# A threshold search moved from a stage of its own into the steps of a 16-head attention, with one branch at the end

### What is the reference?

```python
def step(carry, _):
    xc, active, history, done = carry
    h = relu(einsum('btc,fc->btf', xc, Wm) * active[:, None, :])
    x_new = einsum('btf,cf->btc', h, Wp)
    pooled = x_new.mean(axis=1)
    ck = relu(pooled @ Wc1.T) @ Wc2.T                 # 32 x 1536
    new_mask = topk_mask(softmax(ck), 512)
    combined = clip(history + new_mask, 0, 1)
    novelty = (combined - history).sum(axis=1).mean() / 512
    done_next = done | (novelty < 0.7)
    return where(done, xc, x_new), where(done, active, new_mask), where(done, history, combined), done_next
# three steps from active = history = first 512 channels, done = False
x = x + xattn(...)
x = x + ffn(layernorm(x))
x = x + attention16(layernorm(x), ctx, ctx, mask)
x = x + mla16(rmsnorm(layernorm(x))) ... ; then moe
```

### What was edited?

After FFN step 1 the kernel goes straight to the first 16-head attention, as if `done` were true. Ahead of its steps a block computes the logits, one count for the sign, and splits each key into a high and a low number. The search then has 2 times 8 rounds; a round takes two attention steps, its three trials are ScalarE passes of Sign with a running sum, its total one TensorE product, its digit two places in the VectorE order. Ties, selection and novelty are computed in the first and the last group of the mixture of experts. At the end the flag is loaded, and if it is 0 all is computed again from the FFN on, with the old routing. Constants of the attentions (bias copies, masks, zeroed V and ONE) are made once, by GpSimd in the FFN step; the joined weights of the second attention are made in the setup of the first.

```diff
+        l0_ffn(nc, "ffn", psum, X, X2, X3, *moments_of, ident, ones, ffn_weights, router, shared, True)
+        attention16(nc, "l1", True, psum, X2, X2, *moments_of, ident, ident_bf, cols, l1_weights, mla_weights, shared, ctxT_in, None,
+                    router, search)
...
+        flag = nc.values_load(router["done"][0:1, 0:1], min_val=0, max_val=1)
+        with nc.If(flag == 0):
+            nc.all_engine_barrier()
+            l0_ffn(nc, "ffn_again", psum, X, X2, X3, *moments_of, ident, ones, ffn_weights, router, shared, False)
...
+            @block.gpsimd
+            def _(pool):
                 inverse_roots(pool, rstd, scales[1][:, 0, :], scales[2], slice(GB, B)).then_inc(all_scales, 1)
+                if constants:
+                    constants(pool, router, shared, zeroed, selected)
...
+def run_round_steps(eng, body):
+    for n in range(-2, 4):
+        body(n, n % 2, n // 2)
+    with eng.Fori(0, ROUNDS - 2) as i:
+        body(2 * i + 4, 0, i + 2)
+        body(2 * i + 5, 1, i + 2)
+    for n in range(2 * ROUNDS, 2 * ROUNDS + 2):
+        body(n, n % 2, n // 2)
+    with eng.Fori(0, B // 2 - 3 - ROUNDS) as i:
+        body(2 * i + 2 * ROUNDS + 2, 0, i + ROUNDS + 1)
+        body(2 * i + 2 * ROUNDS + 3, 1, i + ROUNDS + 1)
+    for n in range(B - 4, B + 2):
+        body(n, n % 2, n // 2)
...
+                def total_trials(k, n):
+                    if round_there(k):
+                        wait(pe, tried, k + 1)
+                        wait(pe, out_scaled, n + 1)
+                        pe.matmul(psum[:, 6, 3 * P:3 * P + 12], router["same_entry"][:, :],
+                                  search["count"][:, :].unsqueeze(2).broadcast_to([P, 3, 4]), start=True, stop=True).then_inc(totalled, 1)
+
+                def body(n, par, k):
                     turn_group(n - 1, 1 - par, 3)
                     turn_input(n + 1)
+                    if router and par == 0:
+                        total_trials(k - 1, n - 2)
                     project(n - 2)
...
+                def try_number(k, d):
+                    if round_there(k):
+                        if d == 0:
+                            wait(act, trials_ready, k)
+                        c = act.activation(search["tried"][:, d, :], search["key"][:, :], ACT.Sign, bias=search["bias"][:, d:d + 1],
+                                           scale=search["per_unit"][:, :], accum_out=search["count"][:, d:d + 1])
+                        if d == 2:
+                            c.then_inc(tried, 1)
+
+                def body(n, par, k):
                     copy_q(n + 1)
                     copy_group(act.copy, act, n - 1, 2)
                     copy_k(n + 1, 1 - par)
                     exp_b(n, par)
+                    if router and par == 1:
+                        try_number(k, 1)
                     copy_group(act.copy, act, n, 0)
+                    if router and par == 1:
+                        try_number(k, 2)
                     exp_a(n + 1, 1 - par)
+                    if router and par == 0:
+                        try_number(k, 0)
...
+                def next_trials(k):
+                    if round_there(k):
+                        t = search
+                        wait(dve, trials_ready, k)
+                        wait(dve, digit_read, k + 1)
+                        dve.tensor_scalar(t["bias"][:, :], t["offsets"][:, :], t["below4"][:, :], t["digit4"][:, :], ALU.add, ALU.subtract)
+                        dve.tensor_scalar(t["per_unit"][:, :], t["per_unit"][:, :], 4.0, None, ALU.mult)
+                        i = dve.tensor_scalar(t["below4"][:, :], t["below4"][:, :], t["digit4"][:, :], 4.0, ALU.subtract, ALU.mult)
+                        if isinstance(k, int) and k == ROUNDS - 1:
+                            i.then_inc(halved, 1)
+                            second_half()
+                        else:
+                            i.then_inc(trials_ready, 1)
...
+                def body(n, par, k):
                     copy_input(dve, n + 1)
                     copy_group(dve.tensor_copy, dve, n - 1, 3)
+                    if router and par == 0:
+                        read_digit(k - 1, n - 2)
                     add_projection(n - 2)
                     max_b(n, par)
                     take_stats(n - 2)
+                    if router and par == 0:
+                        next_trials(k - 1)
                     shift_b(n, par)
```

More of the change, by code:

```diff
@@ L89, in mega_kernel @@
         psum = ctx.enter_context(nc.psum_tensor("psum", [P, 8, 512], F32))
[L91 to L114, removed]
+        l0_attention(nc, psum, X, stats6, mean, rstd, mhalf, small, ident, ident_bf, ones, cols,
+                     later_weights, x_in, cols_in, ctx_in, keep_in, lnow_in, lnob_in, wq0_in, wkv0_in, wo0_in)
@@ new lines, in mega_kernel @@
+        pooledT = sb("pooledT", [D, B])
+        router = dict(same_entry=sb("same_entry", [P, P]), earlier=sb("earlier", [P, P]), history=sb("history", [P, Q4]),
+                      maskT=sb("maskT", [P, 3, P]), done=sb("done", [P, 1], I32), wc1=ffn_weights["wc1"], wc2=ffn_weights["wc2"],
+                      pooledT=pooledT)
+        search = search_tiles(sb)
+        shared = dict(V=[sb(f"V{i}", [P, 4 * (P + 8)]) for i in range(2)], ONE=sb("ONE", [P, 4 * (32 + 8)]),
+                      own_rows=sb("own_rows", [P, 16]), row_pairs=sb("row_pairs", [P, 2, 4]), own_slots=sb("own_slots", [P, 4]),
+                      l1_bias=sb("l1_bias", [P, 4, C], BF16), mla_bias=sb("mla_bias", [P, 4, P], BF16), l1_mask=l1_weights["mask"],
+                      wdkvT=sb("wdkvT", [LAT, D]), joined=sb("joined", [D, 2, D]))
@@ L117, in inverse_roots @@
+        nc.end_all_ifs()
 def inverse_roots(pool, out, of, mhalf, some):
@@ L767, in _ @@
                 def _(dve):
+                    if not first_only:
+                        for b in range(B):
+                            dve.bn_stats(stats6[:, b, :], X[:, b, :]).then_inc(x_stats, 1)
+                        dve.wait_ge(x_stats, B)
                     moments(dve, stats6, mean, small, moments_step)
@@ L798, in _ @@
[L798 to L805, removed]
+                    pool.wait_ge(powed, 1)
@@ new lines, in l0_ffn @@
+        constants = make_constants if first_only else None
+        ffn_step(nc, phase, psum, bufs, X, X, X2, XN, stats6, mean, (rstd, small, mhalf), wm, wp, None, pooledT, ident, None, 1,
+                 constants, router, shared)
+        if not first_only:
+            route(nc, phase, psum, pooledT, wc1, wc2, same_entry, earlier, history, maskT, done, ident, ones, None, 1)
+            for step in (2, 3):
+                ffn_step(nc, phase, psum, bufs, XN, X, X2, XN, stats6, None, None, wm, wp, maskT, pooledT, ident, done, step)
+                if step == 2:
+                    route(nc, phase, psum, pooledT, wc1, wc2, same_entry, earlier, history, maskT, done, ident, ones, done, step)
@@ new lines, in make_constants @@
+def make_constants(pool, router, shared, zeroed, selected):
+    same_entry, earlier = router["same_entry"], router["earlier"]
+    own_rows, pairs, own_slots, ONE, bias = (shared[k] for k in ("own_rows", "row_pairs", "own_slots", "ONE", "mla_bias"))
+    pool.memset(same_entry[:, :], 0.0).then_inc(zeroed, 1)
+    pool.memset(earlier[:, :], 0.0).then_inc(zeroed, 1)
+    pool.memset(own_rows[:, :], 1.0).then_inc(zeroed, 1)
+    pool.memset(bias[:, 0, :], 0.0).then_inc(zeroed, 1)
+    pool.memset(ONE[:, :], 0.0).then_inc(zeroed, 1)
+    for q in range(2):
+        pool.memset(shared["V"][q][:, :], 0.0)
+    pool.wait_ge(zeroed, 5)
+    for slot in range(4):
+        pool.memset(ONE[:, slot * 40:slot * 40 + 8], 1.0)
+    n = 0
+    pool.affine_select(out=bias[:, 0, :], in_=bias[:, 0, :], compare_op=ALU.is_ge, fill=-1e9, base=0,
+                       pattern=[[-1, P]], channel_multiplier=1).then_inc(selected, 1)
+    pool.affine_select(out=own_rows[:, :], in_=own_rows[:, :], compare_op=ALU.is_ge, fill=0.0, base=0,
+                       pattern=[[-8, 16]], channel_multiplier=1).then_inc(selected, 1)
+    n = 2
+    pool.wait_ge(selected, n)
+    pool.affine_select(out=own_rows[:, :], in_=own_rows[:, :], compare_op=ALU.is_ge, fill=0.0, base=7,
+                       pattern=[[8, 16]], channel_multiplier=-1).then_inc(selected, 1)
+    n += 1
+    for q in range(4):
+        pool.wait_ge(selected, n)
+        v = same_entry[:, :].rearrange("p (a c) -> p a c", a=4)
+        pool.affine_select(out=v, in_=v, compare_op=ALU.not_equal, fill=1.0, base=-32 * q,
+                           pattern=[[0, 4], [-1, 32]], channel_multiplier=1).then_inc(selected, 1)
+        n += 1
+        if q < 3:
+            later, pattern = earlier[:, 32 * (q + 1):], [[-1, 32]]
+            if q < 2:
+                later = later.rearrange("p (a c) -> p a c", a=3 - q)
+                pattern = [[0, 3 - q], [-1, 32]]
+            pool.affine_select(out=later, in_=later, compare_op=ALU.not_equal, fill=1.0, base=-32 * q,
```

(139 more changed lines are left out.)

164 lines of the change are left out of this document (88 added, 76 removed).

### What does the profiler show before the change?

The page is one execution under the profiler, slowest core; times in us unless marked ns, Lnnn a source line. Parts: engine busy times, 40 slices in busy tenths (PEclk is TensorE's granted clock), DMA queues, the critical chain, the costliest instruction groups (busy, mean ns, idle before and its releaser), DMA issues. The chain is left out here.

```text
span 1403.6 us, 38151 instructions
## 1 busy us (share of the span) xinstructions
PE 1232.4 (88%) x13722; PEld 882.8 (63%) x13722; DVE 964.3 (69%) x2172; ACT 764.4 (54%) x2005; POOL 568.8 (41%) x582
## 2 busy tenths in 40 slices
PE   1799999999999949811499999869999979999998
PEld 0466666666666634311388888748888867777775
DVE  5467767676767745676399999859999983443332
ACT  1587887878788722200266666536666643333332
POOL 3586656666565640000332222163333323433333
PEclk9899999999999989955599999969999998999999
DMA  8000000000000000000000000010000000000000
GB/s 211 6 2 1 0 0 0 0 0 0 0 0 0 1 1 0 0 0 1 11 12 9 9 10 9 4 61 2 0 0 0 0 3 1 11 14 7 7 7 16
DMA packets 22736, 14.65 MB, mean 10 GB/s; under 512 B 6378, under 2 KB 21610, under 8 KB 22540
## 3 DMA queue, kind: packets, MB, share of 16 engines
q1 hardware_dynamic: 22520, 13.75, 3.7%
q10 hardware_dynamic: 148, 0.01, 0.0%
HBM read 11.66 MB, written 2.10 MB: 10 GB/s over the span
## 5 line engine op out<-in xcount | busy, mean ns | idle before, releaser
L684 POOL TENSOR_TENSOR r_norm<-ssm,mhalf 128x24 f32<-128x24 f32 x32 | 134.8, 4212 | 162.1 <-DVE ssm L589 162.1
L1744 ACT ACTIVATE hid<-psum 128x512 f32<-128x512 f32 x128 | 76.3, 597 | 136.7 <-PE psum L1692 136.7
L527 ACT ACTIVATE l_probs<-psum,l_n_max 128x248 f32<-128x248 f32 x256 | 117.0, 480 | 57.5 <-DVE l_n_max L607 57.5
L1805 DVE TENSOR_TENSOR prod<-psum,combine 128x512 f32<-128x512 f32 x64 | 44.3, 692 | 144.0 <-PE psum L1702 143.7
L1836 POOL TENSOR_TENSOR acc<-acc,prod 128x512 f32<-128x512 f32 x64 | 81.1, 1268 | 147.1 <-DVE prod L1805 147.1
L1702 PEld LDWEIGHTS psum<-w,hid 128*128 128x128 f32 x1024 | 123.1, 192 | 26.8 <-issue 26.8
L1702 PE MATMUL psum<-w,hid 128*128 128x128 f32 x1024 | 123.4, 275 | 0.0
L1692 PE MATMUL psum<-moe_hT,w 128*128 128x512 f32 x256 | 122.2, 605 | 0.0
L1565 POOL TENSOR_TENSOR l_QX<-l_qT,l_own_slots 128x512 f32<-128x512 f32 x32 | 33.3, 1040 | 147.6 <-ACT l_qT L1440 147.6
L691 POOL TENSOR_TENSOR qkn<-qk,r_norm 128x1536 f32<-128x1536 f32 x32 | 88.3, 2761 | 2.5
L1565 POOL TENSOR_TENSOR mla_QX<-mla_qT,mla_own_slots 128x512 f32<-128x512 f32 x32 | 33.3, 1040 | 135.4 <-ACT mla_qT L1440 135.4
(11 more groups left out here) (309 smaller groups left out, 3387.8 us busy)
## 6 DMA issues: line engine op xcount, KB each, us to landing
X<-x_in SPq DMA_DIRECT2D x8, 256.0 KB, 5.0
out_dram<-acc SPq DMA_DIRECT2D x32, 64.0 KB, 1.5
CT<-ctx_in SPq DMA_DIRECT2D x8, 240.0 KB, 6.2
l_cT<-ctxT_in SPq DMA_DIRECT2D x32, 60.0 KB, 1.8
w<-w_in SPq DMA_DIRECT2D x1, 1024.0 KB, 5.1
wm<-wm_in SPq DMA_DIRECT2D x1, 768.0 KB, 4.2
wp<-wp_in SPq DMA_DIRECT2D x1, 768.0 KB, 6.7
wkv<-wkv_in SPq DMA_DIRECT2D x1, 512.0 KB, 5.3
```

Of the source, the lines that this page charges most:

```text
L527: e = act.activation(probs[u][:, h, :], psum[:, 2 * u + h // 2, (h % 2) * K:(h % 2 + 1) * K], ACT.Exp, bias=n_max[u][:, h:h + 1], accum_ou ...
L684: pool.tensor_tensor(r_norm[:, :], ssm[:, :], mhalf[:, 0:3 * H], ALU.pow).then_inc(s["norm_inverted"], 1)
L1744: act.activation(hid[i % RING][:, :], psum[:, 2 + i % BANKS, :], ACT.Silu).then_inc(activated[i], 1)
```

### How long did it take before?

| | |
|---|---|
| time, median of 3 | 1404.56 us |
| profiled execution: time, span | 1405.34 us, 1403.6 us |
| mean granted TensorE clock | 0.937 |
| PE busy | 1232.4 us (88%) |
| DVE busy | 964.3 us (69%) |
| ACT busy | 764.4 us (54%) |
| POOL busy | 568.8 us (41%) |

### What was expected?

The prediction took the serial threshold search, with nothing beside it, to bound the stretch between the first FFN step and the first attention. Sum: 1404.6 - 82.5 saved + 22 added = 1344 us, 8 in 10 between 1332 and 1358.

### Faster or slower?

The kernel now needs 2.8% less time.

The kernel after the change takes 1365.01 us (median of 4 runs, 1362.49 to 1365.86) against 1404.23 us: ratio 0.9716, 95% interval 0.97 to 0.9733. The forecast was 1344 us with a range to 1358 us, so it is faster as forecast, but by 39 us and not by 60.

A forecast was written before the change was run, and what follows sets the result against it.

The forecast's parts named there:

- The stretch removed: Between first FFN step and first attention: 78.5 us saved, plus 2 + 2 us in FFN prelude and second attention's setup, 82.5 us.
- The number of rounds: Search inside the first attention's steps: eight rounds at 1.6 us each, 13 us added.
- The price of a round: In the attention steps: 1.6 us added per round, with three ScalarE passes over 384 elements at about 0.6 us each.
- VectorE's share: In each search round: some 0.7 us of small VectorE work added.
- The switch to the second half: In the first attention: 3 us added for the switch to the search's second half and the loop turns.
- The branch at the end: At the kernel's end: a flag load and a jump on every engine, 4 us added, from three skipped blocks before.
- The experts: MoE stage: takes the rest of the selection off its bound, 2 us added.
- The strongest way to the other side: ScalarE passes between exponentials: reload or equal stall, over 3.4 us for each of 24, gives near 1408 us; slower 0.02.

### Why was the prediction wrong in size and right in direction?

The prediction was 1344 us, range 1332 to 1358; measured were 1365.01 us, 7 us outside it. The main cause of the gain is the serial threshold search that is no longer between the FFN step and the first 16-head attention: the gap fell from 89.1 to 8.5 us. The main cause of the missing 21 us is the price of the sixteen search rounds inside the attention's steps: 38 us, where 16 us had been put down for them and the switch between the halves of the search. With that work alone left out of the steps, the kernel took 1326.74 us. A round is a pair of attention steps with three ScalarE passes (each compares 384 keys a row with one trial value and sums the outcome), one TensorE product of the counts, and VectorE's operations on the digit.

- **The stretch removed: right.** Forecast was that the attention would begin 78.5 us earlier, and 2 + 2 us from the FFN's prelude and the second attention's setup, 82.5 us together. Cut at the same operations it is 84.1 us up to the first attention (80.6 of them in the gap, 2.1 in the FFN's prelude, the rest in the FFN and ahead of it), and 1.7 us in the second setup (the gap from the last statistics to its first input, 909.91 to 919.79 us before and 864.60 to 872.75 us after): 85.8 us. This profiled execution flatters the change: in those of the six experiments, which change next to nothing ahead of the rounds, the first attention begins 0.8 to 3.1 us later. By the two profiled executions the gain is 85.8 us, less 38.8 in the first attention and 4.1 at the end, so 43 us, where the medians give 39.
- **The number of rounds: wrong.** This is the step that failed first. The prediction spoke of "the eight rounds"; the search has two halves of eight, the diff's range is `0 <= k < 2 * ROUNDS`, and the trace has 48 passes, three for each of sixteen rounds. Its own 1.6 us a round, taken 16 times, are 25.6 us and not 13, and the sum would have been 1357 us, just inside its range.
- **The price of a round: too low.** Forecast 1.6 us, measured 2.43 us (a pair of steps went from 13.37 to 15.80 us). A ScalarE pass was taken at 0.6 us, from operations of "120 and 960 elements" without a running sum; the first of them is in truth a copy of 512 elements on 120 partitions, 0.59 us. A pass takes 0.75 us and then 0.24 us to read the running sum. Without the three passes the kernel took 1345.95 us and a round cost 1.08 us instead of 2.43. Two of the three stand ahead of what TensorE waits for, 0.67 and 0.90 us; the second, in an idle time, costs nothing seen. With the passes cut from 384 to 8 elements the round lost 0.63 us (1356.56 us in all), and with the third pass moved into the idle time 0.67 us (1356.05 us). The prediction had named this wait of TensorE, but not priced it from the order of the operations.
- **VectorE's share: too low, and wrong in what counts.** The prediction put down 0.7 us of small operations. They take 1.2 us, because a write of three columns takes 0.89 us where its shortest is 0.27 us: it runs beside a 1.04 us operation of GpSimd on SBUF and ends with it. With these operations earlier in VectorE's order, clear of GpSimd, the kernel took 1356.69 us; with them left out altogether 1356.41 us. So 8 us of the 38 are this wait, and the rest of the digit's work was hidden. The Trainium skill, SBUF — State Buffer, section "Who interferes with whom", says that a `tensor_scalar` of VectorE can take the port pair that it shares with GpSimd and that whoever comes first blocks the other. That the write is held up agrees with the trace, with 0.89 us against 0.28 us for the same three columns; that the first comer wins is not borne out by the starts on record: with the third pass moved the write starts 0.04 us ahead of GpSimd's operation, takes 1.10 us all the same, and GpSimd's keeps its 1.04 us.
- **The switch to the second half: about right.** Forecast 3 us with the loop turns; the step with the switch took 10.45 us against 8.43 us, so 2 us. It took 3.7 us with the short passes and 3.1 us with the third pass moved; why stays open. The loop turns cost nothing: with the rounds left out, the steps took their 13.37 us a pair.
- **The branch at the end: right.** Forecast 4 us from three skipped blocks; from the start of the last store to the end of the span it took 4.30 us before and 8.43 us after.
- **The experts: 2 us forecast, none measured.** From the last statistics of the second attention to the last store it took 247.48 us before and 247.38 us after. The selection's operations on VectorE fit into its waits for TensorE.
- **The strongest way to the other side: not there.** It was a reload of ScalarE's function, or a stall as long, of over 3.4 us a pass. No reload stands between the exponentials and the passes; a pass starts right with the end of the copy or exponential before it (on record 0.1 to 0.2 us ahead of that end), and a whole round, with all three passes, costs 2.43 us.

The granted clock was at its lower level (0.50) in the removed stretch, and the mean rose from 0.937 to 0.967. That is no gain of its own: TensorE was busy there for 13.9 of 88 us and stood waiting for the rest.

### What carries over to other kernels?

Work moved from a serial stage into a full pipeline is not free merely because an engine shows idle time: ask for each operation what stands behind it in its engine's order and who waits for that, and put it where the engine itself waits. Count how often it runs from the loop's range, before the price of one. Price a reduction on ScalarE with its read of the running sum, and look at what GpSimd does at the moment when a small VectorE operation between SBUF tiles would start.

### What was not expected of the hardware?

- A ScalarE pass with a running sum has a high floor: 0.38 to 0.45 us for 8 elements and 0.69 to 0.78 us for 384, and 0.19 to 0.27 us more to read the sum. The Trainium skill, ScalarE: Activation LUTs, section "What ACT_TABLE_LOAD costs", gives 186 ns and 0.833 ns an element, and 93 ns more for each operand read from a 128x1 tile, as bias and scale are here. An estimate from it is 0.38 us for 8 and 0.69 us for 384 elements. The trace agrees with it at its shortest passes, and the read of the sum comes on top.
- A VectorE write of 3 columns took 0.88 us beside GpSimd and 0.28 us clear of it, and moving three small operations by two places in VectorE's order gave 8 us of 1365.
- Leaving VectorE's digit work out altogether gave no more (1356.41 us) than moving it (1356.69 us), although VectorE had been busy 97% of a step before the change.
